# A state-space mixer turned round: channels on partitions instead of tokens

### What is the reference?

```python
proj = hidden_states @ in_proj_w.T              # gate | x, B, C | dt
hBC = silu(depthwise_conv4(hBC) + conv_b)
dt = softplus(dt + dt_bias); A_dt = -exp(A_log) * dt; x_dt = x * dt
A_cumsum = cumsum(A_dt)                         # inside a chunk
M = (C @ B.T) * exp(segment_sum(A_dt))          # per head, 128 x 128
Y_diag = M @ x_dt
states = (B * exp(A_cumsum[-1] - A_cumsum)).T @ x_dt   # carried from chunk to chunk
Y_off = (C @ states) * exp(A_cumsum)
y = Y_diag + Y_off + D * x
y = y * rsqrt(mean(y**2) + eps) * norm_w * silu(gate)
return y @ out_proj_w.T
```

### What was edited?

y, the gate and z now have channels on the partitions and tokens on the free axis. Tiles of the gate are 128 channels by 512 tokens; the first four are made ahead of the loop, and the last four slots make none. The transposes of z are gone. The inter-chunk product has the state as its stationary operand, in four pieces; its decay by token comes by a broadcast DMA (`e_bc`). The head products have `xtok`, scaled in place by dt, as stationary (64 columns), `lm` as moving operand (128 columns), and write the upper or lower half of the partitions. G = B·C and B transposed are kept for the 8 chunks of a group (`gb`), made in the first half step only. The skip D*x comes from `xch` with D as a scalar per partition. Squares are added by GpSimd and summed over partitions by TensorE at the end. `lm` has one buffer instead of two; the tanh of a unit goes to the banks of its product.

```diff
@@ ScalarE
-            def tanh_unit(k, dst):
-                act.activation(th_u[:, :], dst, ACT.Tanh).then_inc(sem["tanh_u"], 1)
+            def tanh_unit(k, th, dst):
+                act.activation(th, dst, ACT.Tanh).then_inc(sem["tanh_u"], 1)
...
+            def gate_tanh(q):
+                act.wait_ge(sem["gate_ready"], q + 1)
+                if not (isinstance(q, int) and q == 0):
+                    act.wait_ge(sem["gate_silu"], q)
+                act.activation(th_g[:, :], p_gate, ACT.Tanh, scale=0.5).then_inc(sem["gate_tanh"], 1)
...
-                            tanh_unit(conv_no(no), unit_dst(half, unit))
+                            tanh_unit(conv_no(no), prod, unit_dst(half, unit))
                         if c < NCH - 1 or more:
                             g2, h2 = norm_half(g, half + (c + 1) // NCH)
-                            if not start:
-                                act.wait_ge(sem["ydiag"], n)
-                            decays(n + 1, (c + 1) % NCH, h2 % 2, g2)
+                            act.wait_ge(sem["ydiag"], n + 1)
+                            tok_copies(n + 1, g2, h2, (c + 1) % NCH)
+                            decays(n + 1, (c + 1) % NCH, h2, g2)
...
-                        if c < NCH - 1 or more:
-                            act.wait_ge(sem["xskip"], n + 1)
-                            act.wait_ge(sem["mmat"], n + 1)
-                            tok_copies(n + 1)
@@ VectorE
+            def add_skip(hs, half, c):
+                sl = slice(c * CHUNK, (c + 1) * CHUNK)
+                for i in range(XT):
+                    d = skip[:, bass.ds(hs * XT + i, 1)]
+                    if c == 0:
+                        last = dve.scalar_tensor_tensor(y[:, i, :], xch[half][:, i, sl], d, p_ydiag[:, i * 128:(i + 1) * 128],
+                                                        ALU.mult, ALU.add)
+                    else:
+                        last = dve.scalar_tensor_tensor(y[:, i, :], xch[half][:, i, sl], d, y[:, i, :], ALU.mult, ALU.add)
+                last.then_inc(sem["y" if c == 0 else "y_skip"], 1)
...
-                            dve.tensor_tensor(heads(y[:, :]), heads(p_yoff), per_head(tabs[half][:, 1, c, :]),
-                                              ALU.mult).then_inc(sem["yoff_e"], 1)
+                            dve.wait_ge(sem["e_in"], 32 * (7 * hs + c))
+                            dve.tensor_tensor(flat(y[:, :, :]), p_yoff, flat(e_bc[:, :, :]), ALU.mult).then_inc(sem["yoff_e"], 1)
...
-                            dve.tensor_tensor(y[:, :], y[:, :], xskip[:, :], ALU.add).then_inc(sem["y_sum"], 1)
+                            add_skip(hs, half, c)
@@ GpSimd
-                        pool.tensor_tensor(heads(xdt[:, :]), heads(xtok[:, :]),
-                                           per_head(tb[:, 3, c, :]), ALU.mult).then_inc(sem["xdt"], 1)
+                            pool.wait_ge(sem["xdec"], 7 * hs + c + 1)
+                        pool.tensor_tensor(heads(xtok[:, :]), heads(xtok[:, :]),
+                                           per_head(tb[:, 2, c, :]), ALU.mult).then_inc(sem["xdt"], 1)
...
-                        pool.tensor_tensor(heads(xskip[:, :]), heads(xtok[:, :]), per_head(dskip[half][:, :]),
-                                           ALU.mult).then_inc(sem["xskip"], 1)
+                            add_squares(n - 1, (c - 1) % NCH, first and n <= NCH)
@@ TensorE
             def unit(no, buf, prelude):
                 pe.wait_ge(sem["unit_l"], no + 1)
                 if prelude is None:
-                    pe.wait_ge(sem["tap"], 3 * conv_no(no))
+                    pe.wait_ge(sem["unit_done"], conv_no(no))
...
+            def gate(q, hs, place):
+                i, sl = place
+                pe.wait_ge(sem["gate_l"], XT * hs + i + 1)
+                if not (isinstance(q, int) and q == 0):
+                    pe.wait_ge(sem["gate_silu"], q)
+                product(p_gate, [((gate_wh[:, i, k, :], gate_wl[:, i, k, :]), (xt_h[:, k, sl], xt_l[:, k, sl]))
+                                 for k in range(KT)]).then_inc(sem["gate_ready"], 1)
...
+                if half == 0:
+                    if copies is not None:
+                        pe.wait_ge(sem["bc_copied"], copies)
+                    pe.wait_ge(sem["gate_silu"], n + XT)
+                    pe.matmul(p_bg[:, 0:128], b_mat[:, sl], c_mat[:, sl], start=True, stop=True)
+                    pe.transpose(p_bg[:, 128:256], b_mat[:, sl], ident[:, :]).then_inc(sem["bg"], 1)
-
-            def z_transpose(m):
-                pe.wait_ge(sem["z"], m + 1)
-                for i in range(XT):
-                    mm = pe.transpose(p_tr[:, i * 128:(i + 1) * 128], zg[:, i * 128:(i + 1) * 128], ident[:, :])
-                mm.then_inc(sem["ztr"], 1)
...
+            for q in range(XT):
+                gate(q, 0, (q, slice(0, 512)))
...
-                            pe.matmul(p_yoff, bc[:, 1, sl], state[:, :], start=True, stop=True).then_inc(sem["yoff"], 1)
+                            for i in range(XT):
+                                mm = pe.matmul(p_yoff[:, i * 128:(i + 1) * 128], state[:, i * 128:(i + 1) * 128], c_mat[:, sl],
+                                               start=True, stop=True)
+                            mm.then_inc(sem["yoff"], 1)
...
                         for h in range(HH):
-                            hc = slice(h * HEAD_P, (h + 1) * HEAD_P)
-                            mm = pe.matmul(p_ydiag[:, hc], lm[c % 2][:, h, :], xdt[:, hc], start=True, stop=True)
+                            i, a = h // 2, h % 2
+                            mm = pe.matmul(p_ydiag[64 * a:64 * a + 64, i * 128:(i + 1) * 128],
+                                           xtok[:, h * HEAD_P:(h + 1) * HEAD_P], lm[:, h, :], start=True, stop=True)
                         mm.then_inc(sem["ydiag"], 1)
```

More of the change, by code:

```diff
@@ L144, in mamba @@
         xch = [xch0, t("xch1", [128, XT, TOK])]
-        bc = t("bc", [128, 2, TOK])
-        bc_next = t("bc_next", [128, 2, TOK])
+        b_mat = t("b_mat", [128, TOK])
+        c_mat = t("c_mat", [128, TOK])
+        c_next = t("c_next", [128, TOK])
         raw = t("raw", [128, KT * HC + XT])
-        gate_wh = [t(f"gate_wh{i}", [128, KT, HC], F32R) for i in range(2)]
-        gate_wl = [t(f"gate_wl{i}", [128, KT, HC], F32R) for i in range(2)]
+        gate_wh = t("gate_wh", [128, XT, KT, 128], F32R)
+        gate_wl = t("gate_wl", [128, XT, KT, 128], F32R)
         out_wh = t("out_wh", [128, XT, DIM], F32R)
@@ L152, in mamba @@
         cw = t("cw", [128, CONV_TILES, 5])
-        tabs = [t(f"tabs{i}", [128, 5, NCH, HH]) for i in range(2)]
-        dskip = [t(f"dskip{i}", [128, HH]) for i in range(2)]
+        skip = t("skip", [128, HSTEPS * XT])
+        tabs = [t(f"tabs{i}", [128, 4, NCH, HH]) for i in range(2)]
         abc = [t(f"abc{i}", [128, HH, CHUNK]) for i in range(2)]
-        lm = [t(f"lm{i}", [128, HH, CHUNK]) for i in range(2)]
-        gb = t("gb", [128, 2, 128])
+        lm = t("lm", [128, HH, CHUNK])
+        e_bc = t("e_bc", [128, XT, CHUNK])
+        gb = t("gb", [128, NCH, 2, 128])
         xtok = t("xtok", [128, HC])
-        xdt = t("xdt", [128, HC])
         xdec = t("xdec", [128, HC])
-        xskip = t("xskip", [128, HC])
         state = t("state", [128, HC])
-        y = t("y", [128, HC])
-        zg = t("zg", [128, HC])
-        th_u = t("th_u", [128, TOK])
+        y = t("y", [128, XT, CHUNK])
+        th_g = t("th_g", [128, 512])
+        zg = t("zg", [128, XT, TOK])
         zt_h = t("zt_h", [128, XT, CHUNK], F32R)
@@ L232, in mamba @@
         PRE_TILES = [DT_TILE, 0, 1, 2, 3, HSTEPS * XT, HSTEPS * XT + GROUPS]
-        PRE_DST = [None] + [xch[0][:, i, :] for i in range(XT)] + [bc[:, 0, :], bc[:, 1, :]]
+        PRE_DST = [None] + [xch[0][:, i, :] for i in range(XT)] + [b_mat[:, :], c_mat[:, :]]
         def unit_raw_of(no):
@@ L255, in norm_half, with gate_place, gates_at, bg_made @@
             return (g + 1, 0) if half == 2 else (g, half)
-        def p_fin(k):
[L258 to L264, removed]
+        def gate_place(c):
+            return c % XT, slice(512, TOK) if c < XT else slice(0, 512)
+        def gates_at(last, half, c):
+            return not (last and half and c >= XT)
+        def bg_made(g, half, c):
+            return NCH * g + (c if half == 0 else NCH - 1) + 1
+        def p_fin(k):
+            return psum[:, (0, 2)[k % 2] if k < NCH // 2 else 4 + k % 2, :]
         def groups(eng, group):
@@ L343, in group @@
                         hs = 2 * g + half
+                        start = first and half == 0 and c == 0
                         more = not (last and half)
                         if last and half == 1 and c == 0:
-                            sp.wait_ge(sem["xtr"], n)
+                            sp.wait_ge(sem["y"], n)
                             sp.dma_start(x1, x.rearrange("(c p) d -> p c d", p=128)).then_inc(sem["fin_x"], 16)
@@ L369, in group @@
```

(123 more changed lines are left out.)

251 lines of the change are left out of this document (133 added, 118 removed).

### What did one profiled run look like?

The page is one execution under the profiler, slowest core; times in us unless marked ns, Lnnn a source line. Parts: engine busy times, 40 slices in busy tenths (PEclk is TensorE's granted clock), DMA queues, the critical chain, the costliest instruction groups (busy, mean ns, idle before and its releaser), DMA issues. The chain is left out here.

```text
span 2034.5 us, 30312 instructions
## 1 busy us (share of the span) xinstructions
PE 1929.3 (95%) x9704; PEld 1562.3 (77%) x9704; DVE 1530.5 (75%) x1847; ACT 1005.2 (49%) x2280; POOL 1148.2 (56%) x851
## 2 busy tenths in 40 slices
PE   6499999999999999999999999999999999998996
PEld 5378888888788878888788878887888788776885
DVE  7877787777687767778677757777776877796777
ACT  5355555454455545555545545554555555532431
POOL 3475647566555665665555645566557475742433
PEclk9799999999999999999999999999999999988998
DMA  2321212122122221221222112222112122201211
GB/s 102 110 100 69 86 67 83 63 76 78 46 74 71 73 83 67 79 72 68 67 78 76 60 55 73 81 73 79 67 68 81 63 92 67 89 21 42 73 46 42
DMA packets 55536, 145.63 MB, mean 72 GB/s; under 512 B 11841, under 2 KB 17089, under 8 KB 51266
## 3 DMA queue, kind: packets, MB, share of 16 engines
q1 hardware_dynamic: 55362, 143.46, 20.7%
HBM read 138.19 MB, written 5.25 MB: 71 GB/s over the span
## 5 line engine op out<-in xcount | busy, mean ns | idle before, releaser
L699 DVE SCALAR_TENSOR_TENSOR xch<-psum,cw,xch 128x1023 f32<-128x1023 f32 x180 | 229.7, 1276 | 240.1 <-ACT xch L522 240.0
L544 ACT ACTIVATE lm<-abc,tabs 128x128 f32<-128x128 f32 x1024 | 312.8, 388 | 42.1 <-POOL abc L422 37.3
L958 PE MATMUL psum<-xt_h,unit_wh 128*128 128x512 f32 x656 | 264.3, 403 | 39.9 <-issue 24.2
L476 POOL TENSOR_TENSOR xdt<-xtok,tabs 128x512 f32<-128x512 f32 x128 | 207.9, 1624 | 166.6 <-ACT xtok L549 166.6
L1096 PEld LDWEIGHTS psum<-xdt,lm 128*128 128x128 f32 x2048 | 249.8, 193 | 63.4 <-issue 52.3
L472 POOL TENSOR_TENSOR xdec<-xtok,tabs 128x512 f32<-128x512 f32 x112 | 149.5, 1335 | 248.5 <-ACT xtok L549 234.7
L958 PE MATMUL psum<-xt_l,unit_wh 128*128 128x512 f32 x656 | 261.5, 399 | 0.0
L958 PE MATMUL psum<-xt_h,unit_wl 128*128 128x512 f32 x656 | 260.9, 398 | 0.0
L1096 PE MATMUL psum<-xdt,lm 128*128 128x64 f32 x2048 | 244.7, 273 | 6.5 <-DVE lm L882 6.5
L882 DVE TENSOR_TENSOR lm<-lm,gb 128x1024 f32<-128x1024 f32 x128 | 187.5, 1465 | 62.0 <-ACT gb L551 41.7
L958 PE MATMUL psum<-gate_wh,xt_h 128*128 128x512 f32 x512 | 212.6, 415 | 0.7 <-ACT gb L551 0.7
(11 more groups left out here) (172 smaller groups left out, 4288.1 us busy)
## 6 DMA issues: line engine op xcount, KB each, us to landing
abc<-acs_scratch SPq DMA_DIRECT2D x128, 512.0 KB, 3.8
unit_raw<-w_unit SPq DMA_DIRECT2D x79, 256.0 KB, 2.6
raw<-w_out SPq DMA_DIRECT2D x16, 1026.0 KB, 5.0
raw<-w_gate SPq DMA_DIRECT2D x16, 1024.0 KB, 4.8
f_raw<-w_unit SPq DMA_DIRECT2D x20, 256.0 KB, 2.6
down_raw<-w_down SPq DMA_DIRECT2D x11, 256.0 KB, 2.8
acc<-x SPq DMA_DIRECT2D x2, 1024.0 KB, 6.5
tables_scratch<-xch SPq DMA_DIRECT2D x1, 2048.0 KB, 7.6
```

Of the source, the lines that this page charges most:

```text
L476: pool.tensor_tensor(heads(xdt[:, :]), heads(xtok[:, :]), per_head(tb[:, 3, c, :]), ALU.mult).then_inc(sem["xdt"], 1)
L544: last = act.activation(lm[c % 2][:, h, :], abc[c % 2][:, h, :], ACT.Exp, bias=tabs[half][:, 0, c, h:h + 1])
L699: dve.scalar_tensor_tensor(dst[:, j:TOK], prod[:, 0:TOK - j], w[:, 3 - j:4 - j], dst[:, j:TOK], ALU.mult, ALU.add).then_inc(sem["tap"], 1)
L958: mm = pe.matmul(dst, a, b, start=(i == 0), stop=(i == n - 1))
```

### What were the times without the change?

| | |
|---|---|
| time, median of 3 runs | 2035.69 us (2035.08 to 2038.61) |
| profiled execution, span | 2034.5 us |
| TensorE busy | 1929.3 us (95%) |
| VectorE busy | 1530.5 us (75%) |
| GpSimd busy | 1148.2 us (56%) |
| ScalarE busy | 1005.2 us (49%) |
| TensorE busy in 200 to 400 us | 200.0 us, granted clock 1.00 |
| TensorE busy in 0 to 120 us | 75.8 us |

### What was expected?

TensorE was taken to bound the kernel in the 16 head steps. 2036 - 61 + 25 + 8 = 2008 us without overlap of the column halves, near 1920 with it; predicted 1995 us, range 1920 to 2030.

### Faster or slower?

Change in run time: +5.1%.

The changed kernel takes 2142.32 us (median of 4 runs, 2135.43 to 2147.59); the kernel before took 2037.15 us beside it. The ratio is 1.0514, with a 95% interval of 1.0496 to 1.0532: 105 us slower.

The account below looks back on a forecast made before the run.

Parts of the forecast that it names:

- Up to 1.3 us, about 25 us in all: Units in adjacent slots, two pairs per half step: the next unit's matmuls wait for the silu, up to 1.3 us each.
- The rest stays off the path, just: VectorE's skip in four pieces, one buffer of lm and GpSimd's squares were taken to add no time.
- the forecast's other terms: Start 2036 us; 61 saved on TensorE, up to 100 if column halves overlap, 8 more for gates ahead of the loop.
- some 8 us more: Start: four gates ahead of the loop, each followed by tanh and silu, cost some 8 us, partly given back at the end.
- The transposes of z and half of the B·C products: TensorE's queue: z transposes vanish in 128 slots, 45 us; B·C product and B transpose stay in 64 slots only, 16 us.
- the overlap of the two column halves: Head products: both column halves work at once, saving up to 0.8 us a slot, 100 us; chance one in three.
- near 1920: The forecast total in us if the two column halves of the head products overlap; 2008 without overlap.
- The strongest way to the other side: Loads into column halves break TensorE's pipelining: head products take 2.5 us instead of 1.73, costing 100 us, giving 2105 us.

### Why was the prediction wrong?

The prediction was 1995 us, with 1920 to 2030 as its range; the change took 2142.3 us, against 2037.2 us for the kernel before.

**The main cause is the wait of each unit for the silu of the unit before.** Tanh is written into the PSUM banks that the next unit's product needs, so TensorE must wait until VectorE has read it. In the changed kernel with a tanh buffer in SBUF, this wait alone, put in or left out, moves the time from 1995.4 to 2102.1 us: 107 us, as much as the whole loss. Without the wait and with that buffer, the change is 42 us faster than the kernel before; the wait adds 107 us and the place of the tanh in PSUM 40 us, which makes the 105 us lost. The wait is that dear since VectorE comes late to the silu: with its skip as one addition (the factor D left out), the wait and the place of the tanh together cost 96 us instead of 147.

**"Up to 1.3 us, about 25 us in all" for this wait: the step that failed.** The loop has 16 steps of eight slots, one chunk each. A unit, a projection of 128 channels, runs in five of the eight, and must wait where the slot before has one too, that is behind slots 0 and 3. The mechanism was named and mis-sized by a factor of four. The 1.3 us were right for the kernel they were read from: the same wait put into the old kernel costs 33 us (2069.9 us). But it was carried over to a kernel in which both ends of the gap had moved. Behind slot 3, TensorE reaches the place of the next unit 4.50 us after the start of the head products instead of 5.29, since those products became shorter. The silu ends 8.52 us after it instead of 6.53: VectorE's skip takes 1.84 us instead of 0.60 and the low part of z (the split operand of the output projection) 1.10 instead of 0.60 in the slot read, and without the transposes of z the head products begin 0.35 us sooner after the unit that VectorE is working on. So 1.25 us became 4.0 us behind slot 3, and 0.55 us became 2.0 us behind slot 0. Over 15 steps that is 15 x (4.0 + 2.0) = 90 us of idle time, and TensorE's waits for the silu sum to 90.2 us. The whole difference of the two traces is 109 us: TensorE is idle 77 us longer (some other waits became shorter, that for GpSimd's scaled x by some 14 us) and busy 32 us longer, of which the slower clock below makes about 30. Every saving on TensorE widened the gap that it then had to wait out.

**The clock was left out.** Idle time has a second price. After a gap of 3.9 us the next six matmuls started 0.43 us apart instead of 0.23, that is at 1.2 GHz instead of 2.4. An estimate from the distances between starts: projection matmuls of 512 columns that started over 0.3 us apart with no idle time between cost about 66 us beyond 0.228 us each in the changed kernel, 57 us with the own tanh buffer and the wait, 27 us without the wait, and 40 us before. So the clock cost some 26 us of the 105 us, as a part of the waits' price and not beside it.

**"The rest stays off the path, just" was wrong too.** That is VectorE's skip (the addition of D*x) in four pieces, one buffer of `lm` and GpSimd's squares, all put at nothing. The head products wait 91.9 us for `lm`, their masked moving operand, which VectorE makes, in the changed kernel (6.5 us before). Of these, 80 us lie in the three of eight slots without a unit. With the skip as one addition of 128x512 and without its factor D, the time falls by 93 us to 2049.4 us, and with the own tanh buffer and no wait as well to 1953.2 us. Yet the count of instructions alone is not dear: four pieces in the old kernel, on top of the wait, gave 2075.2 us against 2069.9, no measurable difference. Dear are four pieces that read two tensors in SBUF while GpSimd is at work: 3.2 us beside it and 0.9 us alone in that old kernel, and in the changed kernel GpSimd is idle in only 5 of 112 skips instead of 68. This is read from timelines; no run moved GpSimd's scalings away. The Trainium skill, page "SBUF — State Buffer", section "SBUF: two separate sides", says that a VectorE instruction with two SBUF inputs and a GpSimd instruction that reads SBUF share a pair of ports: the one that starts first has it for its whole length and the other is blocked. The trace agrees by these times, and the changed kernel's instructions of 128x512 with one input in PSUM stay at 0.67 to 0.69 us throughout. What the forecast had at nothing can be sized: the own tanh buffer without the wait took 1995.4 us, where the forecast's other terms, with the head products as measured, give 2036 - 61 - 90 + 8 = 1893 us. TensorE's waits for `lm` grew by 70 us there, those for GpSimd's scaled x stand at 18.9 us, and the start took 23 us more than before instead of 8. That 1995.4 us is also the figure of the forecast is luck. One buffer of `lm` instead of two is a rival for a part of these waits: no run put the second buffer back.

**The tanh in PSUM costs 39 us beyond the wait, and why is open.** With the wait kept, a tanh buffer in SBUF gives 2102.1 us against 2141.1 us with tanh in PSUM and the sums of squares placed alike. The multiplication of `lm` by G takes 1.26 us on average with the buffer in SBUF and 1.51 us without, and GpSimd's mask 1.28 against 1.58 us, and TensorE waits 75.5 instead of 94.0 us for `lm` and 13.6 instead of 22.6 us for the gate's silu. That fits a shift of GpSimd against VectorE, but no run moved GpSimd alone.

**The start.** The forecast for four gates ahead of the loop was "some 8 us more", partly given back at the end: it was 20.8 us, and the end gave nothing back (204.4 and 204.3 us). The four gates share one bank and each waits for VectorE, which has the taps of two units in its queue; the longest wait is 16.7 us. Four banks give 12.5 us back (2129.8 us).

**What was right.** The transposes of z and half of the B·C products left TensorE's queue, 61 us by the distances of the trace before. The head products went to 1.02 us from 1.73, by the overlap of the two column halves that had one chance in three: 0.7 us in 128 slots, 90 us, of which the step into them takes back some 12 us (0.52 us from the matmul ahead instead of 0.43). The sum with that overlap comes to 1908 us and not "near 1920". TensorE's busy time in the loop fell by 89 us, less than these terms, of which the lower clock explains 26 us and the rest was not traced; its idle time grew by 174 us, from 34 to 208. The strongest way to the other side, head products slowed to 2.5 us, did not happen: the loss came from waits, not from the matmuls.

### What carries over to other kernels?

When a change shortens the busiest engine's queue and adds a wait, don't size the wait by the trace of before: shift both ends by what the change does to each engine, and add the slower clock that the trace shows behind its long gaps. Reusing a buffer to save memory is paid in the order of work: here a 4 KB tanh buffer per partition decided between 42 us faster and 105 us slower. A VectorE instruction with two SBUF inputs costs by what GpSimd does beside it (here 0.9 us for four short ones alone, 3.2 us beside it), so look at both timelines before calling its work cheap.

### What did the runs show of the hardware that was not expected?

Fp32 matmuls with 64 stationary columns, writing to the two partition halves in turn, ran 16 records in 1.02 us for 128 moving columns each, where 16 records of 64 moving columns with 128 stationary ones took 1.73 us: twice the columns in 0.6 of the time. They start in pairs 0.007 us apart, a pair every 0.109 us, so both halves work at once. The borders are not free: from the matmul ahead to the first of them it took 0.52 us instead of 0.43, and from the last of them to the next transpose 0.20 us instead of 0.11 (medians).

A place in PSUM or in SBUF for a buffer that only ScalarE writes and VectorE reads changed the time by 39 us, while the instruction that reads it took 1.22 us in both.
